# Sums over the keys with the values as weights: cross-attention and a product-key expert layer on 8 cores

**Trace summary.** The page is one execution under the profiler, slowest core; times in us unless marked ns, Lnnn a source line. Parts: engine busy times, 40 slices in busy tenths (PEclk is TensorE's granted clock), DMA queues, the critical chain, the costliest instruction groups (busy, mean ns, idle before and its releaser), DMA issues.

```text
span 91.8 us, 1910 instructions; the slowest of 8 cores (89.6 to 91.8 us)
## 1 busy us (share of the span) xinstructions
PE 84.4 (92%) x555; PEld 59.0 (64%) x555; DVE 74.2 (81%) x306; ACT 63.0 (69%) x101; POOL 60.6 (66%) x123
## 2 busy tenths in 40 slices
PE   4999999999999999999986999988999959999990
PEld 1464456878799795789542646422856737888990
DVE  1166579878269899999999999999999997998941
ACT  2311353278869899999999999999999996330000
POOL 1033704019789999999999999889998920794000
PEclk9999999999999999999999999999999999999999
DMA  0899996000000000001900650877797995290011
GB/s 17 190 211 299 316 311 255 4 7 0 0 0 11 0 4 4 0 0 30 200 2 7 121 107 0 170 139 148 143 171 146 182 195 116 41 187 0 0 35 57
DMA packets 3578, 8.78 MB, mean 96 GB/s; under 512 B 368, under 2 KB 1776, under 8 KB 3440
## 3 DMA queue, kind: packets, MB, share of 16 engines
q0 software_dynamic: 1296, 4.72, 27.3%
q1 hardware_dynamic: 1984, 3.54, 13.1%
q10 hardware_dynamic: 288, 0.40, 1.6%
HBM read 3.67 MB, written 0.26 MB: 43 GB/s over the span
## 4 chain that ended last, share of the span: by engine, by line
PE 58%; ACT 20%; issue 12%; DMA 5%; DVE 3%; DVEq 0%; POOLq 0%; ACTq 0%
ACT below L661 12%; PE psum L523 6%; PE psum L471 6%; PE psum L425 6%; DMA probsT<-kept 5%; PE psum L481 5%; PE psum L408 4%; PE psum L491 4%; PE psum L510 4%; PE psum L326 4%; PE psum L343 3%; PE psum L395 3%; ACT simsT L645 2%; PE psum L454 2%; PE psum L384 2%
## 5 line engine op out<-in xcount | busy, mean ns | idle before, releaser
L661 ACT ACTIVATE below<-psum,cut 128x1024 bf16<-128x1024 f32 x26 | 28.3, 1167 | 2.5 <-PE psum L481 2.4
L981 DVE SCALAR_TENSOR_TENSOR scores<-psum,scores 128x1024 f32<-128x1024 f32 x15 | 18.2, 1223 | 1.0 <-PE psum L491 0.7
L481 PE MATMUL psum<-spread,simsT 128*128 128x512 f32 x52 | 17.5, 439 | 0.7 <-DVE scores L981 0.5
L491 PE MATMUL psum<-below,below_ident 128*128 128x512 bf16 x52 | 15.0, 382 | 1.7 <-ACT below L661 1.5
L481 PEld LDWEIGHTS psum<-spread,simsT 128*128 128x128 f32 x52 | 8.5, 188 | 5.5 <-DVE scores L981 2.4
L491 PEld LDWEIGHTS psum<-below,below_ident 128*128 128x128 bf16 x52 | 3.9, 99 | 8.4 <-ACT below L661 6.8
L471 PEld LDWEIGHTS psum<-xnT,downT 128*128 128x128 f32 x64 | 8.0, 192 | 0.8 <-ACT wqT L666 0.2
L471 PE MATMUL psum<-xnT,downT 128*128 128x128 f32 x64 | 8.3, 276 | 0.0
L523 PEld LDWEIGHTS psum<-up,geluT 128*128 128x128 f32 x64 | 7.7, 191 | 0.9 <-ACT simsT L645 0.4
L523 PE MATMUL psum<-up,geluT 128*128 128x128 f32 x64 | 8.2, 277 | 0.0
L774 POOL TENSOR_TENSOR scores<-sims 128x1024 f32<-128x1024 f32 x4 | 8.2, 2040 | 0.0
(11 more groups left out here) (101 smaller groups left out, 186.1 us busy)
## 6 DMA issues: line engine op xcount, KB each, us to landing
probsT<-kept POOLq DMA_DIRECT2D x5, 512.0 KB, 4.6
wqT<-in_wqT SPq DMA_DIRECT2D x1, 1024.0 KB, 9.7
probsT<-wqT POOLq DMA_DIRECT2D x2, 512.0 KB, 5.4
probsT<-scores POOLq DMA_DIRECT2D x2, 512.0 KB, 5.0
spread_f<-in_spread SPq DMA_DIRECT2D x1, 512.0 KB, 11.1
downT<-in_downT SPq DMA_DIRECT2D x1, 512.0 KB, 11.9
up<-in_up SPq DMA_DIRECT2D x1, 512.0 KB, 11.9
x_in<-in_x SPq DMA_DIRECT2D x2, 128.0 KB, 5.0
```

Source lines behind the costliest of these rows:

```text
L481: mm = pe.matmul(ps[:, s * BANK:(s + 1) * BANK], simsT[:, t, h, :], spread[:, s * BANK:(s + 1) * BANK], start=True, stop=False, skip_group ...
L491: mm = pe.matmul(bank(b + s), below_ident[:], below[:, b // 2, s * BANK:(s + 1) * BANK], start=False, stop=True, skip_group_check=True)
L661: nc.scalar.activation(below[:, p.bank // 2, :], p.ps[:], ACT.Relu, scale=-1.0, bias=cut[:, t, h:h + 1]).then_inc(below_ready[p.bank // 2], 1)
L981: ins = nc.vector.scalar_tensor_tensor(total, p.ps[:], 0.0, total, ALU.max, ALU.add)
```

**Starting point.**

| | us |
|---|---|
| time, median of 3 runs | 93.5 (93.37 to 93.61) |
| the profiled execution's own time | 93.59 |
| its span on the slowest core | 91.8 |
| PE busy | 84.4 (92%) |
| PEld busy | 59.0 (64%) |
| DVE busy | 74.2 (81%) |
| ACT busy | 63.0 (69%) |
| POOL busy | 60.6 (66%) |

**Reference program.**

```python
Q = split_heads(query @ W_Q.T + b_Q)      # query = layernorm(x), 256 rows a batch; 16 heads of 8
K = split_heads(key_ @ W_K.T + b_K)       # key_ = value = ctx, 64 rows a batch
V = split_heads(value @ W_V.T + b_V)
scores = jnp.einsum('bhqd,bhkd->bhqk', Q, K) / jnp.sqrt(jnp.float32(D_K))
weights = jax.nn.softmax(scores, axis=-1)
attn = jnp.einsum('bhqk,bhkd->bhqd', weights, V)
attn = attn.transpose(0, 2, 1, 3).reshape(b, -1, D_MODEL)
out = attn @ W_O.T + b_O
...
x = x + out
x = x + ffn(layernorm(x))                 # 8 routing heads, top 16 of 32 x 32 experts each
```

**Patch.** In `attend` the roles of the operands are exchanged. The values, padded with zeros from 18 to 32 columns (`v_padded`), are the weights, and the exponentials are the moving data, 128 columns; four pairs of heads write four groups of 32 PSUM partitions of one bank. The sums then lie with the heads on the partitions. ScalarE copies them to SBUF (`copy_heads`, into the memory of `cands`, which is not in use yet), TensorE turns them (`turn_heads`), and `divide` reads the turned sums with the padding left out. The lists of all engines are in a new order, the products are in new banks, the order in which kept pairs are added (`SUMMED`) is another, and there are 20 products of zeros in `KEEP_WARM` instead of 14. The tables of banks and the later parts of the lists are left out here.

```diff
-SUMMED = [[2, 3, 0, 1], [2, 0, 3, 1], [2, 1, 0], [1, 2, 3, 0]]
+SUMMED = [[2, 3, 1, 0], [3, 0, 2, 1], [2, 1, 0], [3, 0, 2, 1]]
...
 KEEP_WARM = {
-    ('kv', 1): 1, ('pairs', 0, 0): 1, ('pairs', 1, 2): 2, ('q', 0): 1, ('q', 2): 1, ('scores', 0, 1): 3,
-    ('simsT', 0, 1): 1, ('y', 0): 4,
+    ('attn', 3): 1, ('heads', 2, 1): 1, ('heads', 3, 0): 1, ('hidden', 2, 1): 1, ('kv', 0): 2, ('kv', 1): 1,
+    ('norm', 2): 1, ('pairs', 0, 4): 1, ('pairs', 1, 0): 1, ('pairs', 1, 2): 1, ('pairs', 2, 4): 1, ('proj', 1): 1,
+    ('proj', 3): 1, ('q', 0): 2, ('scores', 1, 0): 1, ('simsT', 2, 1): 1, ('y', 0): 2,
 }
...
-        v_blocks = sb("v_blocks", [P, BATCHES, PAIRS, 2, DK + 1])
+        v_padded = sb("v_padded", [P, BATCHES, PAIRS, GROUP_ROWS])
+        v_blocks = v_padded[:, :, :, 0:2 * (DK + 1)].rearrange("p b c (a d) -> p b c a d", a=2)
...
+        def mixedT(t, s):
+            return cands[:, t].rearrange("p h c -> p (h c)")[:, s * P:(s + 1) * P]
...
-            attended, mixed = [0] * TILES, [0] * TILES
+            turned, mixed = [0] * TILES, [0] * TILES
 
             def attend(t, s):
 
-                attended[t] += 1
-                if attended[t] == 1:
+
+                ps = claim("heads", t, s)
+                was_read("kv", t // BATCH_TILES)
+                pe.wait_ge(ones_ready, 1)
+                pe.wait_ge(padding_ready, 1)
+                was_read("probs", t, s)
+                for n in range(HALF_CHUNKS):
+                    mm = pe.matmul(ps[n * GROUP_ROWS:(n + 1) * GROUP_ROWS, 0:P],
+                                   v_padded[:, t // BATCH_TILES, HALF_CHUNKS * s + n, :],
+                                   probsT[:, t, s, n * P:(n + 1) * P], start=True, stop=True)
+                give(mm, "heads", t, s)
+
+            def turn_heads(t, s):
+
+                turned[t] += 1
+                if turned[t] == 1:
                     claim("attn", t)
-                    was_read("kv", t // BATCH_TILES)
-                    pe.wait_ge(ones_ready, 1)
-                was_read("probs", t, s)
-                ps = bank(PLACES["attn", t])
-                w = 2 * (DK + 1)
-                for n in range(HALF_CHUNKS):
-                    c = HALF_CHUNKS * s + n
-                    mm = pe.matmul(ps[:, c * w:(c + 1) * w], probsT[:, t, s, n * P:(n + 1) * P],
-                                   v_blocks[:, t // BATCH_TILES, c, :, :].rearrange("p a d -> p (a d)"),
-                                   start=True, stop=True)
-                if attended[t] == 2:
+                was_read("heads", t, s)
+                mm = pe.transpose(bank(PLACES["attn", t])[:, s * P:(s + 1) * P], mixedT(t, s), ident)
+                if turned[t] == 2:
                     give(mm, "attn", t)
 
...
-            warm_up(); project_kv(1); project_kv(0); turn_y(0); turn_y(1); project_q(0); score(0); turn_y(2)
-            turn_y(3); project_q(2); project_q(1); project_q(3); turn_scores(0, 1); score(1); fold_keys(0)
-            turn_scores(0, 0); attend(0, 1); attend(0, 0); score(2); turn_scores(1, 1); turn_attn(0); fold_keys(1)
-            project_out(0); turn_scores(1, 0); score(3); attend(1, 1); turn_fold(); turn_scores(2, 1); turn_norm(0)
-            attend(1, 0); similarities(0); turn_scores(2, 0); turn_attn(1); attend(2, 1); project_out(1)
-            turn_scores(3, 0); turn_scores(3, 1); turn_sims(0, 1); turn_sims(0, 0); attend(2, 0); turn_norm(1)
-            hidden(0, 1); turn_attn(2); similarities(1); project_out(2); pair(0, 5); pair(0, 4); attend(3, 1)
-            attend(3, 0); turn_norm(2); lower(0, 5); lower(0, 4); pair(0, 6); turn_attn(3); similarities(2)
...
+            warm_up(); project_kv(1); project_kv(0); turn_y(0); project_q(0); turn_y(1); score(0); turn_y(2)
+            project_q(1); score(1); turn_scores(0, 0); project_q(2); turn_scores(0, 1); fold_keys(0); attend(0, 0)
+            attend(0, 1); turn_scores(1, 0); turn_heads(0, 0); turn_heads(0, 1); turn_scores(1, 1); score(2)
+            turn_y(3); turn_attn(0); fold_keys(1); project_out(0); attend(1, 0); project_q(3); attend(1, 1)
+            turn_fold(); score(3); turn_norm(0); turn_heads(1, 1); turn_heads(1, 0); turn_scores(2, 1)
+            similarities(0); attend(2, 1); turn_attn(1); turn_scores(2, 0); project_out(1); turn_scores(3, 1)
+            turn_scores(3, 0); attend(2, 0); turn_heads(2, 1); turn_sims(0, 1); attend(3, 0); turn_heads(2, 0)
+            attend(3, 1); turn_sims(0, 0); turn_norm(1); turn_attn(2); similarities(1); project_out(2); pair(0, 5)
+            pair(0, 4); turn_heads(3, 1); turn_heads(3, 0); lower(0, 5); turn_norm(2); lower(0, 4); hidden(0, 0)
...
+            def copy_heads(t, s):
+                p = product(act, "heads", t, s)
+                nc.scalar.activation(mixedT(t, s), p.ps[:, 0:P], ACT.Identity).then_inc(p.done, 1)
...
-            set_up(); copy_y(1); copy_y(0); copy_q(0); copy_y(2); copy_y(3); copy_q(2); copy_q(1); copy_q(3)
-            exps(0, 1); exps(0, 0); copy_attn(0); copy_scores(2, 0); copy_scores(2, 1); exps(1, 1); exps(1, 0)
-            copy_fold(); copy_scores(3, 0); copy_sim_w(); copy_x1(0); copy_norm(0); exps(2, 1); copy_scores(3, 1)
-            copy_sims(0); copy_high(0); copy_attn(1); exps(2, 0); exps(3, 0); exps(3, 1); fetch_gelu(); copy_norm(1)
-            copy_x1(1); copy_attn(2); copy_simsT(0, 1); copy_simsT(0, 0); copy_high(1); copy_sims(1); gelu(0, 1)
...
+            set_up(); copy_y(0); copy_q(0); copy_y(1); copy_y(2); copy_q(1); exps(0, 0); copy_q(2); exps(0, 1)
+            copy_heads(0, 0); copy_heads(0, 1); exps(1, 0); exps(1, 1); copy_attn(0); copy_y(3); copy_scores(2, 1)
+            copy_fold(); copy_scores(2, 0); copy_heads(1, 0); copy_q(3); copy_heads(1, 1); copy_sim_w(); copy_norm(0)
+            copy_scores(3, 1); exps(2, 1); copy_scores(3, 0); copy_sims(0); copy_heads(2, 1); copy_attn(1)
+            copy_high(0); exps(2, 0); exps(3, 1); exps(3, 0); copy_heads(2, 0); fetch_gelu(); copy_x1(1)
+            copy_norm(1); copy_heads(3, 1); copy_x1(0); copy_simsT(0, 0); copy_attn(2); copy_simsT(0, 1)
...
+            nc.gpsimd.memset(v_padded[:, :, :, 2 * (DK + 1):], 0.0).then_inc(padding_ready, 1)
...
-                v = p.ps[:, 0:HEADS * (DK + 1)].rearrange("p (h d) -> p h d", d=DK + 1)
-                k = step(nc.vector.reciprocal(rsum[:, t, :], v[:, :, DK]))
+                v = p.ps[:, 0:2 * P].rearrange("p (c w) -> p c w", w=GROUP_ROWS)[:, :, 0:2 * (DK + 1)]
+                v = v.rearrange("p c (a d) -> p c a d", a=2)
+                by_pair = rsum[:, t, :].rearrange("p (c a) -> p c a", a=2)
+                k = step(nc.vector.reciprocal(by_pair, v[:, :, :, DK]))
                 dve.wait_ge(dve_step, k)
-                nc.vector.tensor_tensor(attn[:, t, :].rearrange("p (h d) -> p h d", d=DK), v[:, :, 0:DK],
-                                        rsum[:, t, :].unsqueeze(2).to_broadcast([P, HEADS, DK]),
+                nc.vector.tensor_tensor(attn[:, t, :].rearrange("p (c a d) -> p c a d", a=2, d=DK), v[:, :, :, 0:DK],
+                                        by_pair.unsqueeze(3).to_broadcast([P, PAIRS, 2, DK]),
                                         ALU.mult).then_inc(p.done, 1)
 
```

More of the change, by code:

```diff
@@ L90 @@
 PLACES = {
[L91 to L109, removed]
+    ('attn', 0): 4, ('attn', 1): 0, ('attn', 2): 6, ('attn', 3): 3, ('attnT', 0): 4, ('attnT', 1): 7,
+    ('attnT', 2): 6, ('attnT', 3): 2, ('fold',): 7, ('heads', 0, 0): 4, ('heads', 0, 1): 5, ('heads', 1, 0): 4,
@@ new lines @@
+    ('heads', 1, 1): 0, ('heads', 2, 0): 1, ('heads', 2, 1): 6, ('heads', 3, 0): 2, ('heads', 3, 1): 3,
+    ('hidden', 0, 0): 3, ('hidden', 0, 1): 0, ('hidden', 1, 0): 0, ('hidden', 1, 1): 7, ('hidden', 2, 0): 0,
+    ('hidden', 2, 1): 7, ('hidden', 3, 0): 7, ('hidden', 3, 1): 0, ('kept', 0, 0): 1, ('kept', 0, 1): 0,
+    ('kept', 1, 0): 0, ('kept', 1, 1): 1, ('kept', 2, 0): 2, ('kept', 2, 1): 3, ('kept', 3, 0): 0,
+    ('kept', 3, 1): 1, ('kv', 0): 1, ('kv', 1): 0, ('norm', 0): 4, ('norm', 1): 1, ('norm', 2): 2, ('norm', 3): 0,
@@ new lines @@
+    ('out', 0): 0, ('out', 1): 0, ('out', 2): 3, ('out', 3): 2, ('pairs', 0, 0): 4, ('pairs', 0, 1): 0,
+    ('pairs', 0, 2): 2, ('pairs', 0, 3): 6, ('pairs', 0, 4): 6, ('pairs', 0, 5): 4, ('pairs', 0, 6): 4,
+    ('pairs', 1, 0): 0, ('pairs', 1, 1): 6, ('pairs', 1, 2): 4, ('pairs', 1, 3): 2, ('pairs', 1, 4): 2,
+    ('pairs', 1, 5): 4, ('pairs', 1, 6): 2, ('pairs', 2, 0): 4, ('pairs', 2, 1): 2, ('pairs', 2, 2): 2,
+    ('pairs', 2, 3): 4, ('pairs', 2, 4): 0, ('pairs', 2, 5): 6, ('pairs', 3, 0): 2, ('pairs', 3, 1): 6,
@@ new lines @@
+    ('pairs', 3, 2): 4, ('pairs', 3, 3): 6, ('pairs', 3, 4): 2, ('pairs', 3, 5): 6, ('probs', 0, 0): 4,
+    ('probs', 0, 1): 6, ('probs', 1, 0): 6, ('probs', 1, 1): 5, ('probs', 2, 0): 1, ('probs', 2, 1): 1,
+    ('probs', 3, 0): 3, ('probs', 3, 1): 2, ('proj', 0): 5, ('proj', 1): 0, ('proj', 2): 1, ('proj', 3): 1,
+    ('q', 0): 3, ('q', 1): 1, ('q', 2): 5, ('q', 3): 6, ('scores', 0, 0): 4, ('scores', 0, 1): 6,
```

(76 more changed lines are left out.)

7 lines of the change are left out of this document (removed).

**Effect.** Faster: a run takes 1.1% less time than it did.

The kernel after took 92.87 us, median of 9 executions (92.08 to 98.06), and the kernel before, beside it, 93.58 us (93.15 to 93.88). By the medians the kernel after is 0.7 us faster. The ratio is 0.9886 with a 95% interval of 0.9847 to 0.9924, faster by 1.1%. The ratios here leave out slow executions (one die at a lower clock, or a time over 1.5% above the kernel's fastest), three of these nine among them and later ten of the kernel before that each have a core that started late, while medians and counts of cores are of all executions. The profiled execution took 92.14 us.

The account below looks back on a forecast made before the run. TensorE was taken to set the pace up to about 30 us, ScalarE with VectorE from 60 to 70 us. About 2 us gained on the chain less 0.6 us for copies gave 1.4 us: 93.5 to 92.1 us, range 90.5 to 93.6.

Parts of the forecast that it names:

- The main step behind the forecast: Shorter sums over the keys let the stage where ScalarE and VectorE set the pace start earlier, by perhaps 2 us.
- TensorE sets the pace up to 30 us: Up to about 30 us TensorE is the limit: busy 4.96 of 5 us from 25 to 30 us.
- The sums fall from 7.8 to 2.6 us, TensorE's work by 2.9 us in all: Sums over the keys: 5.2 us fewer; eight transposes cost 1.0 us, six more products of zeros 1.3 us.
- About 2 us of it lie on the chain and make the later stage begin earlier: Of TensorE's saving, perhaps 2 us on the chain of waits; the ScalarE and VectorE stage (60 to 70 us) starts earlier.
- ScalarE's copies give back 0.6 us in its full stretch: The last tile's two copies probably fall where ScalarE is always busy (60 to 70 us), costing 0.6 us.
- Behind the first mask nothing changes but ScalarE's copies: Later stage, paced by ScalarE and VectorE: none of their work removed; only the last tile's copies add 0.6 us.
- The strongest other way: Copy and turn (0.42 us per half tile) uncovered, late merges wait, copies add 0.8 us: 94.3 us; slower, chance 0.17.

**Why the prediction was right in its number, by luck, and wrong in its reason.**

The forecast was 92.1 us, between 90.5 and 93.6, a gain of 1.4 us. The measured median is 92.87 us, 0.7 us below the 93.58 us of the kernel before beside it. The main step behind the forecast failed: the shorter sums were to make the later stage begin earlier and so to make the gain. They do shorten their stretch, by 1.0 us, but the end of the kernel takes that 1.0 us back. The gain comes from the start, which the sum of the forecast didn't have. That the number fell into the range is luck.

**The main cause.** The measured gain is a start that no longer varies. The time is that of the slowest of eight cores. In the kernel before, TensorE ran at half rate for longer on some cores (the four products of zeros ahead of the first turn of y took 1.89 us against 1.04 us on the others). Those cores reached their first exponential about 2 us late and ended at 91.2 us or more, and 25 of 32 executions had at least one core at or above 91.2 us. The seven without one took 92.0 to 92.6 us: the old kernel is as fast as the new one when no core is late. With two of the four products moved ahead of the second projection of keys and values, and nothing else changed, the kernel before took 92.46 us against 93.6. With the same two moved back, the kernel after took 93.72 us. In both places all four products stand ahead of the turn of y; moved forward, they were followed by the higher rate at about 6.5 to 7 us, and in their old place the late cores reached it only behind 9 us. Why the place of two products decides this, no run shows. The Trainium skill, "TensorE: Matmul & The Clock Gate", section "What's actually happening", says that the throttled clock is the default and that activity releases it, and that the number of slow products differs from run to run with the state of the activity monitor at the kernel's start. The durations on the cores of one execution agree with that, though the granted clock reads 1.00 on all of them. Its advice to model the ramp as under 1% of a typical span does not hold here: late cores took about 2 us of 92 longer, and the metric takes the slowest core.

**TensorE sets the pace up to 30 us.** Right. From the first exponential to the first mask of chosen experts TensorE was busy 19.09 of 19.13 us in the kernel before. With two products of the old form added to each half's sums in the kernel after, about 3.9 us in all, that stretch grew by 3.4 us.

**The sums fall from 7.8 to 2.6 us, TensorE's work by 2.9 us in all.** Too much. The sums fell to 3.4 us, and the total by 1.5 us where like is compared with like (82.0 to 80.4 us on core 0). The 3.2 us between the two pages (84.4 to 81.2 us) hold the slow start of core 6. The Trainium skill, "TensorEngine Tiling (Array Packing)", section "When to Use Tiling", lists this very step, swapping stationary and moving operands, with fourfold column tiling where the moving side has 32 columns; this trace agrees, with 18 columns padded to 32 and 7.8 us before and 3.4 us after.

**About 2 us of it lie on the chain and make the later stage begin earlier.** This term was mis-sized: it was 1.0 us. From the first exponential to the first mask it was 19.13 us before and 18.12 us after, on every core alike: TensorE was busy 1.7 us less in it and idle 0.7 us more. In the new lists the form is worth 3.0 us (with the old form in them this stretch took 21.11 us). But those lists are 2.0 us worse for the old form than the old lists. The new form put into the old lists made the stretch 1.6 us longer: TensorE was busy 1.1 us less in it and idle 2.7 us more.

**ScalarE's copies give back 0.6 us in its full stretch.** Not measured by themselves. Making all eight twice cost 0.53 us up to the first mask and 0.7 us on the median core, so the price is of that size. Its place was another: the last tile's copies stand ahead of the first mask, and most of the price is paid there.

**Behind the first mask nothing changes but ScalarE's copies.** Wrong. From GpSimd's last issue of a merge to the end each core takes 1.0 us longer (13.3 to 14.3 us), and all six kernels that have the new late lists take 14.3 to 14.5 us there. That takes back what the sums gained. By the rows the cause is the order of TensorE's last block: in the new list 1.8 us of work more stands behind the transposes that wait for VectorE's last mask; no run changed this alone. With the eight transposes of another tile moved into TensorE's wait before the block, the stretch stayed at 14.3 us, so that wait is not the cause. So the typical core moved little: its median span is 90.0 us, against 90.3 and 90.0 us in the two sets of executions of the kernel before.

**The rows were those of one core.** The forecast read core 6, the slowest, as if all its stages were typical. It was one of two late starters. Against that core the new kernel's core 6 is 2.3 us ahead at the first mask, which looks like the sums; between the medians of the early cores it is 0.5 us (31.25 and 30.71 us), as the new start is 0.5 us later on them. The spans of all cores could have shown this before the change was made: 91.2 and 91.8 us beside six cores at 89.6 to 90.3.

**The strongest other way** (the copy and turn in series are not covered and the late merges wait again, 94.3 us) came close in its late half: the kernel's end is 1.0 us longer, though by the order of TensorE's work and not, as far as the rows show, by a merge. Its first half did not come: the new lists cover most of the copy and the turn, which the old lists do not.
